# Where VectorE reads its node registers, and two moved steps on TensorE and ScalarE, in the edge loops of a two-layer graph network

## The chip, the cores and the metric

The kernel runs on one core of a Trainium2 chip. A core has TensorE (matmuls into PSUM), VectorE, ScalarE and GpSimd as compute engines, SyncE as a queue for DMAs, and 16 DMA engines. Each engine takes its instructions in order and waits on semaphores. The metric is the device time of the core in microseconds (us); the median of three runs counts.

## The reference

6250 nodes with 256 features, 106250 edges sorted by destination. Each of the two layers normalises x, cuts it at zero, computes over the edges, and adds the result to x.

```python
# layer 1: attention of 8 heads over the incoming edges of each node
q = feats @ Wq.T + bq; k = feats @ Wk.T + bk; v = feats @ Wv.T + bv      # by head
sim = sum_d(q[c] * k[r]) * scale          # per edge: c destination, r source
m = segment_max(sim, c)
p = exp(sim - m[c]); attn = p / segment_sum(p, c)[c]
agg = segment_sum(attn * v[r], c)
x = x + agg @ Wo.T + bo
# layer 2: convolution over the edges with weights from a small edge network
y0 = x0 @ lin1_w0; y1 = einsum(x1, lin1_w1)                  # per node: 64, and 3 x 64
w = silu(edge_scalars @ fc_w1) @ fc_w2                       # per edge: 4 x 64
mid0 = w_a * y0[src] * ea0
mid1 = w_b * einsum('euc,ec->eu', y1[src], ea1)
mid2 = (w_c * y0[src]) * ea1          # three axes
mid3 = (w_d * ea0) * y1[src]          # three axes
agg = segment_sum([mid0, mid1, mid2, mid3], dst)
x = x + c_s * linear(x) + c_x * linear(agg)
```

## The kernel before

Each edge loop is one block in which every engine has its own program; semaphores tie them together. The order of the work on an engine is the order of the calls in its `chunk` or `step` function. `walk` runs that function for the units of the loop: some at the head and the tail written out, the rest in a hardware loop of four units an iteration (`UNROLL = 4`).

**Attention** (`attention_edges`): 104 chunks of 8 edge tiles with 128 edges each. GpSimd gathers keys and values of the source nodes by 8 indirect DMAs a chunk (L707) into one of four buffers; a buffer is free again when VectorE has made its messages. TensorE spreads the queries over the edges (`queries`, L969). VectorE multiplies them with the keys in two halves (`multiply`, L732) and adds up by head (`add_up`, L737). The scores are turned (L982), a running maximum is taken along the edges (`run`, L753) and spread back (`spread`, L759), TensorE subtracts it (`subtract_top`, L990 and L992), ScalarE takes the exponentials (`weigh`, L882 and L886), VectorE makes the messages (`messages`, L765). TensorE sums them by destination with a selection matrix `sel` (`sums`, L1002), which ScalarE makes from the destinations by a square and a `Relu` (`far`, L872, and `near`, L878). ScalarE copies the sums out (`keep`, L891), TensorE turns them (L1010), and VectorE adds them into the node sums at a place that the data give: `sums` (L770 to L775). The first node of a half chunk lies in SBUF (`K.first`) and is read into a register of VectorE with `value_load` (L771); the addition (L774) uses it as its address. One chunk of VectorE takes in units c (products), c - 1 (maximum, messages) and c - 2 (additions). `wrap_first` (L743) is a small copy in one chunk of four.

While the loop runs, finished nodes are worked on, one tile of 128 nodes in two chunks: one chunk has `fetch`, `normalise`, `copy_mean`, the other `join`, `rectify` (two table loads on ScalarE, L907 and L908), `node_gain`, `copy_turned` (L917: copies the turned nodes, a wait for TensorE's L1037), `take` and `residual`.

**Convolution** (`convolution_edges`): 208 steps of 4 edge tiles. GpSimd gathers node rows by 4 indirect DMAs a step (L1818) into one of four buffers. TensorE runs the edge network: a small product (`hidden`, L1994), whose result ScalarE passes through `silu` (L1927), and the wide one (`weights`, L2003), two steps and one step ahead of the edges. VectorE makes the places and messages: `project` (L1844), `weigh_places` (L1849), `wide_messages` (L1858), `dot_axes` (L1871), `plain_messages` (L1865), `dot_third` (L1875), `last_message` (L1879). ScalarE multiplies two of three axes (`project_others`, L1935, 8 instructions) and makes the selection (`select`, L1945 to L1954). TensorE sums by destination (`sums`, L2015 and L2019); VectorE adds the step before into the node sums (`add`: the read at L1883, additions at L1887, L1889, L1891). Every fourth step a node tile is finished: `take` on ScalarE (L1961 to L1963), `finish` on TensorE (L2029) and VectorE (L1897).

Of the kernel before, what the change touches and what calls it, by code (L numbers as in the profile page):

```python
# [27 lines left out]
LAST_NODE = N_NODES + 16  # L28
# [6 lines left out]
TILES = 8  # L35
# [527 lines left out]
def attention_edges(nc, a, K, acc, kv_table, q_table, y_table, skip_table, dst_rows, win_rows, s_turn, S, N):  # L563
# [18 lines left out]
    with ExitStack() as ctx:  # L582
# [131 lines left out]
        def _(v):  # L714
# [52 lines left out]
                                p[:, t, :].unsqueeze(3).to_broadcast([P, HALF, HEADS, HDIM]),  # L767
                                ALU.mult).then_inc(S.msg, 1)

            def sums(c, h):  # L770
                n0 = v.value_load(K.first[0:1, bass.ds(c * TILES + h * HALF, 1)], min_val=0, max_val=LAST_NODE)  # L771
                v.wait_ge(S.agg, c + 1)
                v.wait_ge(S.sum, 2 * c + h)
                v.tensor_tensor(acc[0:ROWS, :, bass.ds(n0, W)], acc[0:ROWS, :, bass.ds(n0, W)],  # L774
                                turned[:, :, h * SPAN:h * SPAN + W], ALU.add).then_inc(S.sum, 1)  # L775
# [40 lines left out]
            def chunk(c, j, i):  # L816
                r, now, past, older = j % R, exists(c), exists(c - 1), exists(c - 2)
                k = i + j // R
                one, two = tile(c, j, i, 0), tile(c, j, i, 1)
                if two:  # L820
                    join(*two)
                if now:
                    v.wait_ge(S.kv[r], 16 * TILES * (k + 1))
                    multiply(c, 0, r)
                    add_up(c, 0, r)
                    if r == 0:
                        wrap_first(c)
                    multiply(c, 1, r)
                if past:
                    run(c - 1, (j - 1) % R, i + (j - 1) // R)  # L830
                if one:
                    normalise(one[0])
                if two:
                    node_gain(two[0])
                if older:
                    sums(c - 2, 0)
                    sums(c - 2, 1)
                if past:
                    spread(c - 1, (j - 1) % R)
                if now:  # L840
                    add_up(c, 1, r)
                if past:
                    messages(c - 1, 0, (j - 1) % R, (j - 1) % 2)
                    messages(c - 1, 1, (j - 1) % R, (j - 1) % 2)
                if two:
                    residual(two[0], two[1])
                if now and r == R - 1:
                    wrap_last(c)
# [4 lines left out]
        def _(act):  # L853
# [72 lines left out]
            def chunk(c, j, i):  # L926
# [8 lines left out]
                    rectify(two[0], two[1])  # L935
                if exists(c - 1):
                    far(c - 1, (j - 1) % 2, 1)
                if two:
                    copy_turned(two[0])
                if exists(c - 1):  # L940
                    near(c - 1, (j - 1) % 2)
                    weigh(c - 1, (j - 1) % 2)
                if one:
                    copy_mean(one[0])
# [767 lines left out]
def convolution_edges(nc, a, K, acc, y_table, skip_table, s_turn, S):  # L1712
# [18 lines left out]
    with ExitStack() as ctx:  # L1731
# [95 lines left out]
        def _(v):  # L1827
# [51 lines left out]
                v.tensor_tensor(msg[:, u, :, EMBED:EMBED + MUL], ps_w[u][:, :, P + MUL:EMBED], dot[:, :, :],  # L1879
                                ALU.mult).then_inc(S.msg, 1)  # L1880

            def add(g, u):
                n0 = v.value_load(K.first[0:1, bass.ds(g * TS, 1)], min_val=0, max_val=LAST_NODE)  # L1883
                nodes = bass.ds(n0, W)
                v.wait_ge(S.agg, g + 1)
                v.wait_ge(S.sum, 3 * g)
# [13 lines left out]
            def step(g, j, i):  # L1900
# [3 lines left out]
                if now:  # L1904
                    project(g, r, i + j // U)
                    weigh_places(g, r)
                    wide_messages(g, r)
                    dot_axes(g, r % 2)
                    plain_messages(r)
                    dot_third(g, r % 2)  # L1910
# [1 line left out]
                if n is not None:  # L1912
                    v.wait_ge(S.out, n + 1)
                if past:
                    add(g - 1, (j - 1) % 2)
                if n is not None:
                    finish(n, (j - 1) % 2)

# [69 lines left out]
        def _(pe):  # L1988
# [43 lines left out]

            def step(g, j, i):
                n = tile(g, j, i)
                if exists(g - 1, STEPS):
                    sums(g - 1, (j - 1) % U, tile(g - 2, j - 2, i) if isinstance(g, int) else i - AHEAD if j == 2 else None)
                if n is not None:
                    finish(n, (j - 1) % 2)
                if exists(g + 1, STEPS):
                    weights(g + 1, (j + 1) % 2)  # L2040
                if exists(g + 2, STEPS):
                    hidden(g + 2, (j + 2) % U, i + (j + 2) // U)

            pe.wait_ge(S.inputs, 48)
            pe.wait_ge(S.weights, 5)
# [398 lines left out]
```

## Time and profile before

| what | value |
|---|---|
| median of 3 runs | 2632.52 us (2628.66 to 2632.78) |
| the profiled execution | 2629.91 us, its span 2628.1 us |
| TensorE busy | 2143.4 us, 82% |
| VectorE busy | 2035.0 us, 77% |
| ScalarE busy | 1631.5 us, 62% |
| GpSimd busy | 1627.2 us, 62% |
| granted TensorE clock, mean | 0.918 of full |

The span has a part before the edges (to about 160 us), the attention loop (to about 1370), a short part between, and the convolution loop (from about 1440 to the end). "Idle before" is the time in which the engine did nothing ahead of an instruction, and the name behind the arrow is what ended it; "issue" means that nothing which the profile shows was waited for.

### The profile page before, as it was taken

What the parts mean: (1) busy time and instruction counts of PE and PEld (TensorE: products, weight loads), DVE (VectorE), ACT (ScalarE), POOL (GpSimd) and SP (SyncE); (2) the same over time, 40 slices, a digit from 0 to 9 for tenths busy, and PEclk for the clock granted to TensorE, in tenths of its full rate; (3) what the DMA queues carried; (4) which work ended last, traced back from release to release, by engine and by line L of the source; (5) the groups of instructions that cost most, each with busy time, mean ns of one, the idle gap of its engine ahead of it and who ended that gap; (6) DMA issues with size and microseconds to landing.
All of it is one profiled execution on the core that took longest, in us unless ns stands there. A gap on an engine that the chain in (4) does not pass through costs nothing. (4 is left out here: it accounts for less than half of the span.)

```text
span 2628.1 us, 57225 instructions
## 1 busy us (share of the span) xinstructions
PE 2143.4 (82%) x13263; PEld 1604.0 (61%) x13263; DVE 2035.0 (77%) x3897; ACT 1631.5 (62%) x5487; POOL 1627.2 (62%) x1673
## 2 busy tenths in 40 slices
PE   6966777777777777777773989999999999999997
PEld 3534455555545555555542777777777777787776
DVE  5547888888888888888873888778777878768785
ACT  2334466655566666656655777777767767667674
POOL 0137776666666666666621777767666667667672
PEclk9987999999999999999985999989888989889897
DMA  7558887777777777777732334334333334334332
GB/s 229 187 193 245 241 247 221 230 229 228 229 227 227 227 226 228 230 227 228 228 117 68 108 113 120 108 105 111 108 106 110 107 103 115 101 97 112 108 109 57
DMA packets 251841, 434.40 MB, mean 165 GB/s; under 512 B 75490, under 2 KB 164322, under 8 KB 251654
## 3 DMA queue, kind: packets, MB, share of 16 engines
q0 software_dynamic: 106496, 327.26, 43.5%
q1 hardware_dynamic: 145286, 106.48, 13.2%
q8 instruction: 21, 0.34, 0.1%
q14 instruction: 38, 0.31, 0.0%
HBM read 387.01 MB, written 46.55 MB: 165 GB/s over the span
## 5 line engine op out<-in xcount | busy, mean ns | idle before, releaser
L1818 POOL DMA_INDIRECT y_c<-y_table,idx_c x832 | 810.6, 974 | 436.6 <-issue 249.4
L707 POOL DMA_INDIRECT kv_f<-kv_table,idx_f x832 | 788.4, 948 | 387.2 <-issue 233.8
L2015 PE MATMUL ps_c_c<-sel_c,msg_c 128*128 128x144 f32 x1664 | 431.5, 343 | 91.8 <-DVE msg_c L1879 90.9
L2019 PEld LDWEIGHTS ps_c_c<-sel_c,msg_c 128*128 128x128 f32 x3328 | 479.9, 204 | 0.0
L2019 PE MATMUL ps_c_c<-sel_c,msg_c 128*128 128x36 f32 x3328 | 469.3, 268 | 0.0
L1935 ACT ACTIVATE turns_c<-y_c,ea_c 128x64 f32<-128x64 f32 x1664 | 418.8, 336 | 25.2 <-DMA y_c<-y_table,idx_c 12.1
L1002 PE MATMUL ps_p_f<-msg_f,sel_f 128*64 128x264 f32 x1664 | 359.2, 431 | 57.6 <-DVE msg_f L765 57.6
L2015 PEld LDWEIGHTS ps_c_c<-sel_c,msg_c 128*128 128x128 f32 x1664 | 271.2, 202 | 166.5 <-issue 147.2
L1002 PEld LDWEIGHTS ps_p_f<-msg_f,sel_f 128*64 128x64 f32 x1664 | 200.7, 152 | 197.5 <-DVE msg_f L765 82.6
L732 DVE TENSOR_TENSOR prod_f<-kv_f,ps_q_f 128x1024 f32<-128x1024 f32 x208 | 252.2, 1212 | 14.7 <-DMA kv_f<-kv_table,idx_f 14.5
L2003 PE MATMUL ps_w_c<-fc_c,hid_c 64*128 64x256 f32 x1664 | 257.8, 432 | 0.0
L737 DVE TENSOR_REDUCE score_f<-prod_f 128x32 f32<-128x1024 f32 x208 | 250.2, 1203 | 3.6
L969 PE MATMUL ps_q_f<-qw_f,selT_f 64*128 64x256 f32 x1664 | 230.5, 421 | 26.4 <-DVE attn_sum L725 23.1
L765 DVE TENSOR_TENSOR msg_f<-kv_f,ps_a_f 128x1024 f32<-128x1024 f32 x208 | 243.0, 1206 | 10.9 <-ACT ps_a_f L886 10.7
L1945 ACT ACTIVATE ps_sel_c<-iota,dst_rel 128x36 f32<-128x36 f32 x832 | 193.2, 277 | 71.7 <-DVE sel_c L1849 71.7
L872 ACT ACTIVATE sel_f<-iota,dst_rel 128x64 f32<-128x64 f32 x832 | 218.1, 334 | 0.0
L969 PEld LDWEIGHTS ps_q_f<-qw_f,selT_f 64*128 64x128 f32 x1664 | 166.7, 204 | 63.0 <-DVE attn_sum L725 23.5
L1858 DVE TENSOR_TENSOR msg_c<-ps_w_c,y_c 128x768 f32<-128x768 f32 x208 | 196.2, 943 | 4.2 <-PE ps_w_c L2003 3.4
L1927 ACT ACTIVATE hid_c<-ps_h_c 128x256 f32<-128x256 f32 x208 | 79.7, 383 | 165.1 <-PE ps_h_c L1994 164.9
L1994 PE MATMUL ps_h_c<-es_c,fc_c 128*128 128x256 f32 x416 | 157.3, 462 | 27.3 <-DVE w_fin_c L1835 21.8
L1871 DVE TENSOR_TENSOR dot_c<-turns_c 128x256 f32<-128x256 f32 x208 | 86.5, 416 | 116.3 <-ACT turns_c L1935 116.3
L2003 PEld LDWEIGHTS ps_w_c<-fc_c,hid_c 64*128 64x128 f32 x1664 | 155.2, 201 | 26.4 <-issue 0.9
(134 smaller groups left out, 3083.4 us busy)
## 6 DMA issues: line engine op xcount, KB each, us to landing
rows_f<-dst_rows SPq DMA_DIRECT2D x208, 64.0 KB
qw_f<-q_table SPq DMA_DIRECT2D x208, 64.0 KB
kv_f<-kv_table,idx_f POOLq DMA_INDIRECT x832
y_c<-y_table,idx_c POOLq DMA_INDIRECT x832
kv_table<-pre_o SPq DMA_DIRECT2D x50, 256.0 KB, 2.0
pre_x<-in_x SPq DMA_DIRECT2D x5, 1280.0 KB, 12.5
q_table<-pre_o SPq DMA_DIRECT2D x50, 128.0 KB, 1.9
skip_table<-pre_x SPq DMA_DIRECT2D x5, 1280.0 KB, 5.3
```

Source lines behind the costliest of these rows:

```text
L707: gp.indirect_dma_start(kv[:, r, t, :], None, kv_table, bass.IndirectOffsetOnAxis(ap=idx[:, r, t:t + 1].bitcast(U32), axis=0)).then_inc(S. ...
L732: v.tensor_tensor(prod[:, h, :, :].rearrange("p (a t) f -> p a t f", a=2), pairs(kv[:, r, :, 0:EMBED], h), ps_q[h][:, :, :].rearrange("p ( ...
L737: v.tensor_reduce(pairs(slot(r).rearrange("p (t h) -> p t h", h=HEADS), h), prod[:, h, :, :].rearrange("p (a t) (h d) -> p a t h d", a=2, ...
L765: v.tensor_tensor(msg[:, u, t, HEADS:MSG].rearrange("p t (h d) -> p t h d", d=HDIM), kv[:, r, t, EMBED:2 * EMBED].rearrange("p t (h d) -> ...
L872: ins = act.activation(sel[:, u, t, :], K.iota[:, 0:SPAN], ACT.Square, scale=-1.0, bias=K.dst_rel[:, bass.ds(c * TILES + t, 1)])
L969: mm = pe.matmul(ps_q[h][:, a_ * PAIR + t, :], selT[half, r % 2, tile * P:(tile + 1) * P], qw[half, r, :], start=True, stop=True)
L1002: mm = pe.matmul(ps_p[h * SPAN:(h + 1) * SPAN, 0:MSG], sel[:, u, h * HALF + t, :], msg[:, u, h * HALF + t, :], start=t == 0, stop=t == HAL ...
L1818: gp.indirect_dma_start(y[:, m, t, :], None, y_table, bass.IndirectOffsetOnAxis(ap=idx[:, m // 2, q:q + 1].bitcast(U32), axis=0)).then_inc ...
L1935: ins = act.activation(turns[:, r % 2, t, k, :], y[:, r, t, (1 + k) * MUL:(2 + k) * MUL], ACT.Copy, scale=ea[:, bass.ds(g * TS + t, 1), k: ...
L2003: mm = pe.matmul(ps_w[u][:, 2 * h + t, :], hid[half, u, t * P:(t + 1) * P], fc2[half, :], start=True, stop=True)
L2015: pe.matmul(ps_a[r % 2][:, 0:4 * W], msg[:, r % 2, t, 2 * P:3 * P], at[:, 0:4, :].rearrange("p k w -> p (k w)"), start=t == 0, stop=t == T ...
L2019: mm = pe.matmul(ps_a[r % 2][:, (4 + m) * W:(5 + m) * W], msg[:, r % 2, t, m * P:(m + 1) * P], at[:, 4, :], start=False, stop=t == TS - 1, ...
```

## The change

Five edits. On VectorE, in the attention loop, the two register reads of a chunk move out of `sums` and are made ahead of `run`. On VectorE, in the convolution loop, the one read moves out of `add` and is made behind `wide_messages`. On ScalarE, in the attention loop, `near` is called ahead of `copy_turned`. On TensorE, in the convolution loop, `hidden(g + 2)` is called at the head of the step, ahead of `sums(g - 1)`, instead of at its end. No arithmetic changes.

```diff
--- before.py
+++ after.py
@@ -767,8 +767,11 @@
                                 p[:, t, :].unsqueeze(3).to_broadcast([P, HALF, HEADS, HDIM]),
                                 ALU.mult).then_inc(S.msg, 1)
 
-            def sums(c, h):
-                n0 = v.value_load(K.first[0:1, bass.ds(c * TILES + h * HALF, 1)], min_val=0, max_val=LAST_NODE)
+            def first_nodes(c):
+                return [v.value_load(K.first[0:1, bass.ds(c * TILES + h * HALF, 1)], min_val=0, max_val=LAST_NODE)
+                        for h in range(2)]
+
+            def sums(c, h, n0):
                 v.wait_ge(S.agg, c + 1)
                 v.wait_ge(S.sum, 2 * c + h)
                 v.tensor_tensor(acc[0:ROWS, :, bass.ds(n0, W)], acc[0:ROWS, :, bass.ds(n0, W)],
@@ -826,6 +829,8 @@
                     if r == 0:
                         wrap_first(c)
                     multiply(c, 1, r)
+                if older:
+                    n0 = first_nodes(c - 2)
                 if past:
                     run(c - 1, (j - 1) % R, i + (j - 1) // R)
                 if one:
@@ -833,8 +838,8 @@
                 if two:
                     node_gain(two[0])
                 if older:
-                    sums(c - 2, 0)
-                    sums(c - 2, 1)
+                    sums(c - 2, 0, n0[0])
+                    sums(c - 2, 1, n0[1])
                 if past:
                     spread(c - 1, (j - 1) % R)
                 if now:
@@ -935,10 +940,11 @@
                     rectify(two[0], two[1])
                 if exists(c - 1):
                     far(c - 1, (j - 1) % 2, 1)
+                if exists(c - 1):
+                    near(c - 1, (j - 1) % 2)
                 if two:
                     copy_turned(two[0])
                 if exists(c - 1):
-                    near(c - 1, (j - 1) % 2)
                     weigh(c - 1, (j - 1) % 2)
                 if one:
                     copy_mean(one[0])
@@ -1879,8 +1885,10 @@
                 v.tensor_tensor(msg[:, u, :, EMBED:EMBED + MUL], ps_w[u][:, :, P + MUL:EMBED], dot[:, :, :],
                                 ALU.mult).then_inc(S.msg, 1)
 
-            def add(g, u):
-                n0 = v.value_load(K.first[0:1, bass.ds(g * TS, 1)], min_val=0, max_val=LAST_NODE)
+            def first_node(g):
+                return v.value_load(K.first[0:1, bass.ds(g * TS, 1)], min_val=0, max_val=LAST_NODE)
+
+            def add(g, u, n0):
                 nodes = bass.ds(n0, W)
                 v.wait_ge(S.agg, g + 1)
                 v.wait_ge(S.sum, 3 * g)
@@ -1905,6 +1913,9 @@
                     project(g, r, i + j // U)
                     weigh_places(g, r)
                     wide_messages(g, r)
+                if past:
+                    n0 = first_node(g - 1)
+                if now:
                     dot_axes(g, r % 2)
                     plain_messages(r)
                     dot_third(g, r % 2)
@@ -1912,7 +1923,7 @@
                 if n is not None:
                     v.wait_ge(S.out, n + 1)
                 if past:
-                    add(g - 1, (j - 1) % 2)
+                    add(g - 1, (j - 1) % 2, n0)
                 if n is not None:
                     finish(n, (j - 1) % 2)
 
@@ -2032,14 +2043,14 @@
 
             def step(g, j, i):
                 n = tile(g, j, i)
+                if exists(g + 2, STEPS):
+                    hidden(g + 2, (j + 2) % U, i + (j + 2) // U)
                 if exists(g - 1, STEPS):
                     sums(g - 1, (j - 1) % U, tile(g - 2, j - 2, i) if isinstance(g, int) else i - AHEAD if j == 2 else None)
                 if n is not None:
                     finish(n, (j - 1) % 2)
                 if exists(g + 1, STEPS):
                     weights(g + 1, (j + 1) % 2)
-                if exists(g + 2, STEPS):
-                    hidden(g + 2, (j + 2) % U, i + (j + 2) // U)
 
             pe.wait_ge(S.inputs, 48)
             pe.wait_ge(S.weights, 5)
```

## Rows read from the trace of the kernel before

**Rows 1.** Windows of both loops: length, busy time (instructions) per engine, clock, DMA

```profile
311.00:322.00 11.00, 8.61 (x50) 5.79 (x48) 9.15 (x14) 4.60 (x15) 8.26 (x10) 0.84 0.89 260
400.00:1300.00 900.00, 683.86 (x4069) 459.05 (x4069) 766.55 (x1223) 545.67 (x1466) 597.40 (x632) 0.94 0.78 227
...
1549.00:2600.00 1051.00, 966.28 (x6660) 809.03 (x6660) 815.91 (x1902) 759.95 (x3107) 719.28 (x741) 0.93 0.39 108
2000.26:2021.94 21.68, 19.54 (x146) 16.19 (x145) 17.52 (x42) 16.44 (x67) 15.10 (x17) 1.00 0.40 111
2021.94:2047.79 25.85, 25.21 (x147) 21.69 (x146) 17.81 (x42) 16.32 (x67) 15.62 (x17) 0.74 0.35 96
```

**Rows 2.** VectorE's groups, 400 to 1300 us: busy, mean ns, idle time before

```profile
L753 DVE TENSOR_TENSOR_SCAN ps_s_f<-win_f,ps_s_f 64x256 f32<-64x256 bf16 x79 | 53.7, 680 | 0.1
L774 DVE TENSOR_TENSOR attn_sum<-attn_sum,ps_a_f 88x120 f32 x158 | 43.6, 276 | 103.0 <-issue 53.1 <-DVE attn_sum L774 49.9
```

**Rows 3.** Timeline of an attention chunk: start, length, engine, line, idle before

```profile
1315.01 0.28 DVE L774 TENSOR_TENSOR attn_sum<-attn_sum,ps_a_f 88x120 f32 x1 [0.73 <-issue]
...
1315.95 0.28 DVE L774 TENSOR_TENSOR attn_sum<-attn_sum,ps_a_f 88x120 f32 x1 [0.67 <-DVE attn_sum L774]
...
1317.76 2.33 DVE L765 TENSOR_TENSOR msg_f<-kv_f,ps_a_f 128x1024 f32<-128x1024 f32 x2
```

**Rows 4.** Instructions of L771, 290.8 to 291.3 us: ns min/median/max, first start

```profile
L771 DVEq TENSOR_LOAD <-first x1: 304/304/304, 290.9 to 290.9; - x1
```

**Rows 5.** Timeline of VectorE, 290 to 312 us

```profile
290.14 1.21 DVE L732 TENSOR_TENSOR prod_f<-kv_f,ps_q_f 128x1024 f32<-128x1024 f32 x1
291.27 0.68 DVE L753 TENSOR_TENSOR_SCAN ps_s_f<-win_f,ps_s_f 64x256 f32<-64x256 bf16 x1
...
292.54 0.28 DVE L774 TENSOR_TENSOR attn_sum<-attn_sum,ps_a_f 88x120 f32 x1 [0.41 <-DVE attn_sum L774]
...
297.81 1.22 DVE L732 TENSOR_TENSOR prod_f<-kv_f,ps_q_f 128x1024 f32<-128x1024 f32 x1 [1.17 <-DMA kv_f<-kv_table,idx_f]
...
307.88 1.22 DVE L732 TENSOR_TENSOR prod_f<-kv_f,ps_q_f 128x1024 f32<-128x1024 f32 x1 [1.18 <-DMA kv_f<-kv_table,idx_f]
```

**Rows 6.** Timeline of two convolution steps

```profile
2005.18 0.95 DVE L1858 TENSOR_TENSOR msg_c<-ps_w_c,y_c 128x768 f32<-128x768 f32 x1
...
2007.10 0.70 PE L1994 MATMUL ps_h_c<-es_c,fc_c 128*128 128x256 f32 x2
2007.43 0.42 DVE L1879 TENSOR_TENSOR msg_c<-ps_w_c,dot_c 128x256 f32<-128x256 f32 x1
...
2008.39 0.23 DVE L1887 TENSOR_TENSOR conv_sum<-conv_sum,ps_c_c 128x72 f32 x1 [0.54 <-issue]
```

**Rows 7.** Timeline of the convolution's first steps

```profile
1516.77 0.94 POOL L1818 DMA_INDIRECT y_c<-y_table,idx_c  x1 [0.30 <-issue]
...
1517.89 0.43 DVE L1871 TENSOR_TENSOR dot_c<-turns_c 128x256 f32<-128x256 f32 x1 [0.17 <-ACT turns_c L1935]
1518.02 1.11 POOL L1818 DMA_INDIRECT y_c<-y_table,idx_c  x1 [0.30 <-issue]
...
1520.96 2.02 ACT L1935 ACTIVATE turns_c<-y_c,ea_c 128x64 f32<-128x64 f32 x8 [1.30 <-DMA y_c<-y_table,idx_c]
...
1526.15 2.02 ACT L1935 ACTIVATE turns_c<-y_c,ea_c 128x64 f32<-128x64 f32 x8 [1.32 <-DMA y_c<-y_table,idx_c]
```

**Rows 8.** Timeline of TensorE's sums in two attention chunks

```profile
1307.19 3.13 PE L1002 MATMUL ps_p_f<-msg_f,sel_f 128*64 128x264 f32 x16
...
1319.02 4.40 PE L1002 MATMUL ps_p_f<-msg_f,sel_f 128*64 128x264 f32 x16 [0.86 <-DVE msg_f L765]
```

**Rows 9.** Waits, 400 to 1300 us: in total, times, longest

```profile
ACT hT_f L917 <- PE ps_n_f L1037: 23.8, 24, 2.1
```

**Rows 10.** Timeline of the convolution's step with a node tile

```profile
2018.76 0.38 ACT L1927 ACTIVATE hid_c<-ps_h_c 128x256 f32<-128x256 f32 x1
...
2019.44 0.51 PE L2015 MATMUL ps_c_c<-sel_c,msg_c 128*128 128x144 f32 x2 [0.97 <-DVE msg_c L1879]
```

## The prediction

> **What bounds the kernel now.** I read four views in this order: the busy time by windows, VectorE's groups of instructions with the idle time before them, the timeline of one unit of each edge loop, and the length of the register reads. Two loops make up most of the span. In the windows [rows 1] no engine is full in either: in the attention loop (400 to 1300 us) VectorE is busy 766.55 of 900 us, the most of any; in the convolution loop (1549 to 2600 us) TensorE 966.28 of 1051. So the limit has to be read from waits.
>
> Attention loop: `run` (L753) is executed once per chunk, 79 times in 900 us [rows 2], so a chunk takes 900 / 79 = 11.39 us. VectorE's largest idle time stands in front of the two additions of `sums` (L774): 103.0 us [rows 2], or 1.30 us a chunk. Half is put down to "issue", half to the addition before. In [rows 3] the reader sees both in one chunk: 0.73 us ahead of the first addition, 0.67 ahead of the second. Each is a register read (L771), of which the load alone takes 304 ns [rows 4]; the register arithmetic behind it makes up the rest.
>
> GpSimd is the next limit. Early in the loop VectorE waits for the gathered rows [rows 5]: `multiply` starts at 297.81 and at 307.88, both times released by the gather, 10.07 us apart. This is what eight gathers cost, and no chunk can go below it.
>
> Convolution loop: an iteration of four steps takes 21.68 us at full clock and 25.85 where the granted clock falls to 0.74 of full on average, that is for part of the time to 1.2 GHz of 2.4 [rows 1]. VectorE idles 0.54 us ahead of `add` (L1887) [rows 6]: its last message product (L1879) starts at 2007.43, the addition at 2008.39, and the read stands between. Here too GpSimd has a pace of its own: with nothing but gathers in the way, ScalarE's products start at 1520.96 and 1526.15 [rows 7], 5.19 us apart, or 20.76 for four steps.
>
> **VectorE, attention loop.** Both reads move from ahead of their additions to behind `multiply(c, 1)`. What hides them there? VectorE's sequencer does not wait for the engine: the load of [rows 4] runs at 290.9, while `multiply` (290.14 to 291.35) executes and `run`, which stands ahead of that load in the program, is still to start at 291.27 [rows 5]. In the new place the reads follow a product that is queued behind a reduction, so about 2.2 us of work lie over two reads of some 0.7 us each. The gap ahead of the first addition becomes 0. The second still waits for the first one's completion. Its price lies between 0 and 0.41 us, the gap where the read had partly run ahead [rows 5]; I take 0.20, since that 0.41 still holds most of a read. Gain: 1.30 - 0.20 = 1.10 us a chunk.
>
> Three things are given back. In one chunk of four `wrap_first` stands between the reduction and the product, so only the product covers the reads: 1.4 us against the 1.13 from `multiply`'s start to `run`'s [rows 5], some 0.3 us, 0.08 a chunk. In chunks with `rectify` ScalarE's and TensorE's chain comes late next. `messages` starts at 1317.76 without idle time before it [rows 3], so the reduction ahead of it hides that chain now; with VectorE 1.2 us earlier the transposes and the subtraction queued behind `queries` end some 0.2 us too late: 0.11 a chunk. And at the low clock `sums` on TensorE takes 4.40 instead of 3.13 us [rows 8], which delays `keep` and all of ScalarE behind it; I let a third of these chunks lose 1 us: 0.15 a chunk. Net: 1.10 - 0.08 - 0.11 - 0.15 = 0.76 us, a chunk of 10.63, still above the gathers' 10.07. The first 14 of 104 chunks run at the gathers' pace or near it already and gain nothing: 90 x 0.76 = **68 us**. The bounds are 90 x 0.3 = 27 and, at the gathers' pace, 90 x 1.32 = 119. The DMA share would go from 0.78 to 0.78 x 11.39 / 10.63 = 0.84; the trace shows 0.89 for 11 us [rows 1], so I charge nothing.
>
> The DMA: Bandwidth & Descriptors page of the Trainium skill (Latency and other measured facts) gives a floor of about 600 ns for such a tensor load. The trace has 304 ns. By the page's figure, which would be an estimate, the two reads would take about 2.0 us, still under 2.2 in three chunks of four and 0.6 us more in the fourth: 14 us less gain. The measured duration stands.
>
> **ScalarE, attention loop.** `near` goes ahead of `copy_turned`. It fills the time in which ScalarE waits for the transposes, 23.8 us in 24 waits of 900 us [rows 9]. Both still stand ahead of `weigh`, and the projection that waits for the copy is queued behind the subtraction on TensorE anyway. At the present pace this is worth nothing; at the new one between 0 and 0.3 us in every second chunk. It is in the 0.2 us above.
>
> **VectorE, convolution loop.** The one read moves behind `wide_messages` (L1858, 0.95 us [rows 6]), with the product of L1849 running when it is reached. It is hidden; the 0.54 us go. Four times 0.54 taken from 21.68 leaves 19.5 us, less than the gathers' 20.76. So the loop becomes bound by GpSimd, and only 21.68 - 20.76 = 0.92 us of the 2.16 are cashed at full clock. But slow stretches are largely absorbed too: gathers run up to four steps ahead while TensorE is slow, and VectorE then catches up at 19.5. From 1549 to 2600 lie 46.6 iterations (those before run at the gathers' pace already): 46.6 x 20.76 = 967 us; I add 15 us for what slow stretches are not absorbed. 1051 - 982 = **69 us**. The bounds are 20 (see the ring below) and 84.
>
> The gathers' pace rests on collisions. Of four gathers one takes 1.11 us and the others 0.94 or 0.95, each with 0.30 ahead of it; the one at 1518.02 overlaps VectorE's addition at 1517.89, whose two inputs both lie in SBUF [rows 7]. The GPSIMD Engine Reference page of the Trainium skill (the table's row on SBUF interfaces) says that GpSimd shares them with VectorE and contends with its instructions of two SBUF inputs. The trace agrees in this pair. If faster VectorE steps met fewer gathers, the pace would fall to 4 x 1.25 us and the gain would grow by about 35 us; if more, it would shrink by as much. I keep the measured 5.19.
>
> **TensorE, convolution loop.** `hidden` (0.70 us [rows 6]) is issued ahead of `sums` instead of behind `weights`: it runs one step earlier, so ScalarE's `silu` no longer waits for it. Nothing is saved on TensorE. What is added is a wait: `hidden(g + 2)` needs `silu(g + 1)`, and `sums`, `finish` and `weights` are queued behind. After the step with `finish`, `silu` ends at 2018.76 + 0.38 = 2019.14 and `sums` starts at 2019.44 [rows 10]; with `hidden` between, it would start near 2019.9, 0.4 us late. VectorE asks for those sums only at the end of its next step, about 4.4 us after 2019.3; 0.45 + 2.95 us of TensorE come before that, leaving roughly 0.7 us. I cost the move at 0 at full clock, and count the low clock, where that slack is gone, among the 15 us. The load of `es` is one step deeper in demand, with four buffers: nothing.
>
> **Sum.** The profiled execution took 2629.9 us (span 2628.1). 68 + 69 = 137 us less is 2493. The median of the three runs is 2.6 us above that execution, so I predict **2495 us**.
>
> **Rivals.**
> Gathers bind everywhere: attention also falls to 10.07 a chunk. For it: VectorE would need only 0.5 us more a chunk. Against: the chunk is then bound by several chains at once. 2632 - 119 - 84 = 2430 us. Chance 0.08.
> TensorE's ring takes the convolution's gain: `silu`, `hidden`, `sums`, `add` miss the 0.7 us of slack in most steps. For it: TensorE works 19.54 of 21.68 us [rows 1]. Against: its inputs come early in three steps of four. Gain 20 instead of 69: 2544 us. Chance 0.17.
> ScalarE's chain takes most of attention's gain, 27 instead of 68: 2536 us. For it: two table loads lie in that chain. Chance 0.12.
> Slower: the read cannot run while a vector instruction is queued and holds everything behind it until the engine is empty. Then both reads in attention stand open at 1.4 instead of 1.30 us (+10 us), and the one in the convolution behind a product at 0.54 + 0.3 us in 208 steps (+62): 2705 us. It decides as soon as a read starts only after the product ahead has ended. Against: [rows 4, 5]. Chance 0.05.
> The reads stay where they were in the built program, or the freed time is refilled at once: 2632 us. Chance 0.03.
> The forecast keeps 0.55.
>
> **Range and chances.** 2445 to 2565 us takes in the forecast with its bounds, the ring and ScalarE's chain; what is left out is 0.08 + 0.05 + 0.03 and some 0.04 of tails. About 0.2%, 5 us, is what a measurement of this kernel tells from no change. Faster: 0.55 + 0.08 + 0.17 + 0.12 less a little for a mix of both chains, 0.91; same 0.04; slower 0.05.
>
> **What would show it.** VectorE's idle ahead of the first L774 and of L1887 near 0 (moved lines, same operations), 0.2 us ahead of the second L774. The register loads running while `multiply` and `wide_messages` run. Chunks of about 10.6 us; convolution iterations of 20.8 at full clock, with GpSimd's gaps at 0.30 us and ScalarE's products released by the gather. No wait of `silu` for `hidden`. A loop that stays at 21.7, or an idle time behind L1858, would make the prediction wrong; so would a new wait of VectorE for TensorE's sums.

## The result and the profile after

The changed kernel takes 2417.76 us (median of 4 runs, 2414.03 to 2418.63), the kernel before beside it 2630.59 (2621.26 to 2632.78). The ratio is 0.9194, with an interval of 0.917 to 0.9219: 212.8 us less, where 137 were forecast. The time lies 27 us below the range's lower end. The profiled execution took 2417.47 us, with a span of 2415.6.

Where the time went is read first from windows that reach from the first to the last instruction of one kind in each loop: `run` (L753) in attention, the wide message (L1858 before, L1864 after) in the convolution. First the kernel before, then the changed one, whose second row is the steady part of attention and whose last is one iteration of four steps in the convolution; the columns are those of [rows 1].

```profile
212.20:1368.80 1156.60, 879.48 (x5181) 588.21 (x5181) 984.43 (x1538) 679.28 (x1849) 767.40 (x811) 0.93 0.78 226
1444.30:2603.30 1159.00, 1067.16 (x7389) 892.05 (x7387) 908.47 (x2115) 842.75 (x3454) 798.77 (x823) 0.93 0.39 107
```

```profile
215.40:1269.30 1053.90, 824.48 (x5181) 565.50 (x5181) 977.89 (x1537) 680.83 (x1849) 765.41 (x810) 0.98 0.84 248
400.00:1200.00 800.00, 628.49 (x4024) 433.13 (x4021) 753.15 (x1213) 539.02 (x1447) 591.55 (x626) 1.00 0.86 254
1342.70:2393.70 1051.00, 972.66 (x7412) 847.31 (x7412) 904.79 (x2115) 826.76 (x3451) 796.69 (x823) 1.00 0.43 118
1991.53:2011.78 20.25, 19.01 (x147) 16.56 (x146) 17.48 (x42) 16.35 (x69) 15.38 (x17) 1.00 0.42 117
```

Attention gave 1156.6 - 1053.9 = 102.7 us (forecast 68), the convolution 1159.0 - 1051.0 = 108.0 (forecast 69), all else 1.8. In attention VectorE and ScalarE do the same work in the same busy time: 984.43 and 977.89 us, 679.28 and 680.83. The idle time between went. A second thing is new: the clock. It was 0.93 in both loops and is now 0.98 in attention and 1.00 in the whole convolution, so TensorE's busy time there fell from 1067.16 to 972.66 us with the same matmuls (7,389 and 7,412 in the records).

The reads are where the forecast put them. Instructions of L771 (the second read of the chunk of 807 us) and of L1889 at the step of 2001 us (ns, first and last start):

```profile
L771 DVEq TENSOR_LOAD <-first x1: 320/320/320, 807.2 to 807.2; - x1
...
L1889 DVEq TENSOR_LOAD <-first x1: 308/308/308, 2000.9 to 2000.9; - x1
```

VectorE's timeline around the first, and its groups from 400 to 1200 us, which answer to [rows 2, 3]:

```profile
806.24 1.22 DVE L737 TENSOR_REDUCE score_f<-prod_f 128x32 f32<-128x1024 f32 x1
807.37 1.21 DVE L732 TENSOR_TENSOR prod_f<-kv_f,ps_q_f 128x1024 f32<-128x1024 f32 x1
...
818.68 0.69 DVE L753 TENSOR_TENSOR_SCAN ps_s_f<-win_f,ps_s_f 64x256 f32<-64x256 bf16 x1 [0.32 <-issue]
```

```profile
L765 DVE TENSOR_TENSOR msg_f<-kv_f,ps_a_f 128x1024 f32<-128x1024 f32 x156 | 181.9, 1203 | 0.0
L753 DVE TENSOR_TENSOR_SCAN ps_s_f<-win_f,ps_s_f 64x256 f32<-64x256 bf16 x78 | 53.1, 681 | 6.4 <-issue 6.4
L777 DVE TENSOR_TENSOR attn_sum<-attn_sum,ps_a_f 88x120 f32 x158 | 43.2, 273 | 15.2 <-DVE attn_sum L777 8.1
```

This load, the chunk's second, starts at 807.2, while the reduction (806.24 to 807.46) runs and the product behind it is still queued. The idle time ahead of the additions (L777) fell from 103.0 us in 900 to 15.2 in 800. What is left ahead of `run` (L753) is 0.32 us in one chunk of four, the one with `wrap_first`.

In the convolution, from 1500 to 2350 us, the groups and then the waits (total, times, longest):

```profile
L1864 DVE TENSOR_TENSOR msg_c<-ps_w_c,y_c 128x768 f32<-128x768 f32 x167 | 157.8, 945 | 0.0
...
L1895 DVE TENSOR_TENSOR conv_sum<-conv_sum,ps_c_c 128x72 f32 x168 | 37.4, 222 | 0.0
...
L1938 ACT ACTIVATE hid_c<-ps_h_c 128x256 f32<-128x256 f32 x168 | 63.7, 379 | 0.0
```

```profile
POOL y_c L1824 <- issue: 190.1, 624, 0.3
PEld ps_h_c L2005 <- ACT hid_c L1938: 124.0, 168, 1.3
ACT turns_c L1946 <- DMA y_c<-y_table,idx_c: 121.3, 124, 1.6
```

Nothing stands ahead of the addition (L1895) any more, where [rows 6] had 0.54 us. ScalarE's products wait for the gathers instead, 124 times in 167 steps, and GpSimd's own waits are almost only its 0.3 us between two gathers. This is the bound that was forecast. `silu` (L1938) waits for `hidden` no more; in exchange `hidden` waits for `silu` in every step, 124.0 us in these 850, and no addition of VectorE comes late by it.

### The profile page after: what moved, and what is told of

Read it like the earlier page. It is cut to its first block and busy times, and to the rows that moved or that the text cites. A ratio compares the mean times of both kernels' runs of the same rounds, so it can differ in the third digit from the quotient of the medians.

```text
span 2415.6 us, 57271 instructions
## 1 busy us (share of the span) xinstructions
PE 1988.5 (82%) x13263; PEld 1531.3 (63%) x13263; DVE 2024.7 (84%) x3897; ACT 1618.0 (67%) x5487; POOL 1623.1 (67%) x1673
## 5 line engine op out<-in xcount | busy, mean ns | idle before, releaser
L2030 PEld LDWEIGHTS ps_c_c<-sel_c,msg_c 128*128 128x128 f32 x3328 | 448.1, 192 | 0.0
L2030 PE MATMUL ps_c_c<-sel_c,msg_c 128*128 128x36 f32 x3328 | 443.3, 258 | 0.0
L2026 PE MATMUL ps_c_c<-sel_c,msg_c 128*128 128x144 f32 x1664 | 398.5, 321 | 4.6 <-DVE msg_c L1885 4.6
L1008 PE MATMUL ps_p_f<-msg_f,sel_f 128*64 128x264 f32 x1664 | 331.5, 400 | 41.0 <-DVE msg_f L765 41.0
L1008 PEld LDWEIGHTS ps_p_f<-msg_f,sel_f 128*64 128x64 f32 x1664 | 187.8, 139 | 161.9 <-DVE msg_f L765 66.6
L2026 PEld LDWEIGHTS ps_c_c<-sel_c,msg_c 128*128 128x128 f32 x1664 | 265.5, 192 | 29.1 <-issue 15.1
L975 PE MATMUL ps_q_f<-qw_f,selT_f 64*128 64x256 f32 x1664 | 218.0, 403 | 27.0 <-DVE attn_sum L725 23.1
L2014 PE MATMUL ps_w_c<-fc_c,hid_c 64*128 64x256 f32 x1664 | 236.9, 404 | 0.0
L1864 DVE TENSOR_TENSOR msg_c<-ps_w_c,y_c 128x768 f32<-128x768 f32 x208 | 196.5, 945 | 3.5 <-PE ps_w_c L2014 3.5
L2005 PEld LDWEIGHTS ps_h_c<-es_c,fc_c 128*128 128x128 f32 x416 | 62.5, 189 | 184.7 <-ACT hid_c L1938 160.7
L988 PE MATMUL ps_s_f<-ident,score_f 128*64 128x128 f32 x312 | 51.4, 274 | 154.9 <-DVE score_f L737 127.7
L2014 PEld LDWEIGHTS ps_w_c<-fc_c,hid_c 64*128 64x128 f32 x1664 | 143.9, 187 | 22.8 <-issue 1.0
```

Source lines behind the costliest of these rows:

```text
L975: mm = pe.matmul(ps_q[h][:, a_ * PAIR + t, :], selT[half, r % 2, tile * P:(tile + 1) * P], qw[half, r, :], start=True, stop=True)
L1008: mm = pe.matmul(ps_p[h * SPAN:(h + 1) * SPAN, 0:MSG], sel[:, u, h * HALF + t, :], msg[:, u, h * HALF + t, :], start=t == 0, stop=t == HAL ...
L2005: pe.matmul(ps_h[:, 0:2 * P], fc1[:, :], es[:, r, :], start=True, stop=True).then_inc(S.hid, 1)
L2014: mm = pe.matmul(ps_w[u][:, 2 * h + t, :], hid[half, u, t * P:(t + 1) * P], fc2[half, :], start=True, stop=True)
L2026: pe.matmul(ps_a[r % 2][:, 0:4 * W], msg[:, r % 2, t, 2 * P:3 * P], at[:, 0:4, :].rearrange("p k w -> p (k w)"), start=t == 0, stop=t == T ...
L2030: mm = pe.matmul(ps_a[r % 2][:, (4 + m) * W:(5 + m) * W], msg[:, r % 2, t, m * P:(m + 1) * P], at[:, 4, :], start=False, stop=t == TS - 1, ...
```

## The experiments

For each run the two windows above are compared. "Chunk" is the mean over 80 chunks, "four steps" the mean over 180 steps of the convolution. The kernel before took 2638.48, 2627.1 and 2630.83 us (medians of 7, 7 and 9 runs) in the three groups of runs: the reads, the orders, the additions in PSUM and the fewer gathers; the doubled reads, the convolution's added matmul and the two versions with both cures; the last two. The changed kernel was timed in none of them, so a difference of some 10 us between times of different groups says little by itself; the windows and groups of the profiles carry such readings.

**The parts by themselves.** One kernel has only VectorE's reads moved, the other only the two orders, on ScalarE and TensorE.

```diff
 # reads alone = the changed kernel with
-                if exists(c - 1):
-                    near(c - 1, (j - 1) % 2)
                 if two:
                     copy_turned(two[0])
                 if exists(c - 1):
+                    near(c - 1, (j - 1) % 2)
                     weigh(c - 1, (j - 1) % 2)
 # and hidden(g + 2) back behind weights(g + 1)
 # orders alone = the kernel before with these two edits the other way round
```

> Only the register reads of VectorE are moved, in both loops; ScalarE's and TensorE's orders are those of before. Theory A (the reads made nearly all of the 213 us, the two orders little): attention loses what near ahead of copy_turned hides, 0.3 us in every second chunk or 52 x 0.3 = 15 us, the convolution stays at the gathers' pace of about 20.4 us per four steps; time near 2435 us, and the granted clock stays at 1.00 in both loops. Theory B (TensorE's earlier hidden product keeps the convolution off its slow stretches): the clock falls again in the convolution as it did before, every five iterations, and the loop costs 30 to 60 us more; 2465 to 2495 us.

> Only ScalarE's and TensorE's orders are changed; the register reads stay ahead of their additions. Theory A: VectorE's gaps of 1.30 us a chunk and 0.54 us a step stand, so nothing of the full-clock time is gained: 2610 to 2632 us, a chunk 11.3 us, four steps 21.7 us at full clock. Theory B (the order on TensorE alone lifts the clock): the slow stretches of the convolution vanish, 40 us less, 2590 us, with four steps still at 21.7.

Reads alone: 2438.09 us, ratio 0.9263 (0.9199 to 0.9327), near the 2435 of theory A. Orders alone: 2602.77 us (2584.15 to 2617.74), ratio 0.9878 (0.979 to 0.9965), between both theories. First the windows of the reads alone and VectorE's group of messages from 400 to 1200 us, then the windows of the orders alone:

```profile
214.40:1290.80 1076.40, 841.07 (x5181) 576.15 (x5181) 983.24 (x1538) 678.16 (x1849) 765.54 (x810) 0.97 0.81 243
...
1364.20:2409.70 1045.50, 1004.10 (x7412) 833.84 (x7410) 903.99 (x2114) 843.03 (x3450) 791.04 (x823) 1.00 0.42 119
...
L765 DVE TENSOR_TENSOR msg_f<-kv_f,ps_a_f 128x1024 f32<-128x1024 f32 x152 | 178.1, 1211 | 19.1 <-ACT ps_a_f L891 17.5
```

```profile
213.90:1369.00 1155.10, 881.10 (x5181) 589.95 (x5181) 985.22 (x1537) 683.97 (x1849) 765.40 (x810) 0.94 0.77 226
1444.70:2578.80 1134.10, 1036.30 (x7406) 879.39 (x7406) 905.94 (x2115) 829.69 (x3454) 799.25 (x823) 0.96 0.39 110
```

The reads carry nearly all, and they alone lift the convolution's clock to 1.00. The orders depend on the reads. In attention, `near` ahead of `copy_turned` is worth nothing alone (1156.6 to 1155.1) and 22.5 us with the reads moved (1076.4 to 1053.9): without it VectorE's messages wait 17.5 us in 800 for ScalarE, with it 0.0. Only some 9 us of the 22.5 are there at full clock, where four chunks take 41.29 us without it and 40.96 with it; the rest comes with more time at the low clock, 0.97 on average instead of 0.98. In the convolution it is the other way. `hidden` moved forward alone takes 1159.0 to 1134.1; four steps at full clock take 21.71 us against 21.72, so it only made the slow stretches shorter: 100 us of this window are at the low clock, 152 were before. With the reads moved there are none left, and it costs 5.5 us (1045.5 to 1051.0): 93 of 732 gathers (those of 183 steps) take over 1 us with it, 67 without. The 5.5 us rest on one profile each.

**Collisions of gathers.** VectorE's two additions of `dot_axes` (L1877) and `dot_third` (L1881) read both inputs from SBUF. Here `project` (L1850) and the first addition write into PSUM instead, into a part of the edge weights' bank that is free once the wide messages are made, so each addition reads one input there.

```diff
+            def free(u):
+                return ps_w[u][:, :, P:P + MUL]
-    v.tensor_tensor(turns[:, r % 2, :, 0, :], y1[:, :, 0, :], ...
+    v.tensor_tensor(free(r % 2), y1[:, :, 0, :], ...
-    v.tensor_tensor(dot, turns[:, u, :, 0, :], turns[:, u, :, 1, :], ALU.add)
+    v.tensor_tensor(free(u), free(u), turns[:, u, :, 1, :], ALU.add)
-    v.tensor_tensor(dot, dot, turns[:, u, :, 2, :], ALU.add)
+    v.tensor_tensor(dot, free(u), turns[:, u, :, 2, :], ALU.add)
 # the wide messages go first, and project waits for them (semaphore wide)
```

> The changed kernel, with the two additions of VectorE that read two SBUF tensors in the convolution reading one of them from PSUM (the product of the first axis and the first sum lie in a consumed part of ps_w), and the wide messages made first. If these additions are what holds a gather up (1.0 to 1.3 us instead of 0.95), the long gathers vanish, the mean of a gather in the convolution falls from 966 to about 948 ns and four steps go from 20.33 to 16 x 1.25 = 20.05 us: 52 x 0.28 = 15 us less, 2403 us. If the long gathers have another cause (DMA rings, waits), their mean stays at 966 and the time at 2418.

2399.68 us, ratio 0.9111 (0.905 to 0.9173), 18 us below the changed kernel (another group of runs; the window of the convolution is 19.3 us shorter). Its window of the convolution and GpSimd's gathers, then the gathers of the changed kernel, both from 1500 to 2350 us:

```profile
1342.00:2373.70 1031.70, 965.29 (x7406) 850.47 (x7406) 908.36 (x2114) 840.73 (x3445) 778.07 (x823) 1.00 0.43 121
...
L1824 POOL DMA_INDIRECT y_c<-y_table,idx_c x681 | 644.0, 946 | 207.5 <-issue 199.0 <-DMA idx_c<-in_src_line 8.5
```

```profile
L1824 POOL DMA_INDIRECT y_c<-y_table,idx_c x670 | 647.2, 966 | 204.1 <-issue 190.1 <-DVE msg_c L1885 8.8 <-DMA idx_c<-in_src_line 5.2
```

A gather takes 946 ns instead of 966, and none of this window takes over 1 us. The edit also changes VectorE's order, but the trace of the changed kernel tells the two apart: each of its 112 gathers of over 1 us, the loop's first left out, overlaps one of these two additions, and of the 489 that overlap none not one is long. Four steps take 19.99 us instead of 20.33. This is 16 x (0.946 + 0.30) = 19.9 us: the gathers' pace with nothing in their way. The GPSIMD Engine Reference page of the Trainium skill (Specifications, the row on SBUF interfaces) says that such instructions of VectorE contend with GpSimd; by that rule, this run agrees.

**What binds each loop.** Attention makes 7 gathers of 8 and the convolution 3 of 4: this kernel leaves out one tile in each chunk and step, whose rows are zeros.

```diff
-    for t in range(TILES):          # attention's gathers
+    for t in range(TILES - 1):
-    for t in range(TS):             # the convolution's
+    for t in range(TS - 1):
```

> The changed kernel with 7 of 8 gathers in attention and 3 of 4 in the convolution (the last tile of each group keeps zeros). If the attention loop is bound by VectorE now and only the convolution by the gathers: a chunk stays at 10.24 us, and four steps fall from 20.33 to VectorE's and TensorE's own 19.5 us, 43 us less in all: 2375 us. If attention is bound by the gathers too, a chunk falls below 10.0 us and the time below 2350. If the convolution is bound by TensorE's ring, nothing moves: 2418.

2342.9 us, one run, where 2375 were expected. Its windows:

```profile
210.30:1263.60 1053.30, 829.62 (x5181) 567.42 (x5181) 978.15 (x1538) 682.71 (x1849) 670.36 (x709) 0.98 0.76 223
1337.10:2320.00 982.90, 964.50 (x7401) 846.30 (x7402) 883.28 (x2114) 829.39 (x3454) 591.84 (x616) 1.00 0.35 99
```

Attention stays at 1053.3 us (its first chunks are faster, the later ones take 10.33 us instead of 10.24): an eighth less to gather brings it nothing as a whole, so neither GpSimd nor the DMA binds it. VectorE, busy for 753 of the 800 us from 400 to 1200 in the changed kernel, does. The convolution falls by 68 us, and four steps to 19.15. So the gathers bind it, and VectorE and the rest would need 19.15, where 19.5 were forecast.

**How much a product hides.** Both reads of attention are made twice: four reads behind `multiply(c, 1)`.

```diff
                 if older:
+                    first_nodes(c - 2)
                     n0 = first_nodes(c - 2)
```

> The changed kernel with both reads of an attention chunk made twice at their new place: four reads, of some 0.7 us each with their register arithmetic. If a reduction and a product cover them (2.2 us), 2.8 us of reads stand out by about 0.6 us in three chunks of four, ahead of the running maximum, and by 0.3 + 1.4 us in the fourth: 104 x 0.85 = 88 us more, 2506 us; the mean idle time ahead of L753 goes from 0.08 to about 0.9 us. If the sequencer runs further ahead than that, nothing is to be seen: 2418 us.

2520.85 us, ratio 0.9583 (0.9527 to 0.964), 103 us above the changed kernel. VectorE's group of `run` from 400 to 1200 us, then the window of attention:

```profile
L753 DVE TENSOR_TENSOR_SCAN ps_s_f<-win_f,ps_s_f 64x256 f32<-64x256 bf16 x70 | 48.1, 686 | 58.9 <-issue 54.9 <-PE ps_s_f L989 3.9
...
213.40:1371.60 1158.20, 900.24 (x5181) 601.52 (x5181) 990.29 (x1537) 681.77 (x1849) 766.09 (x811) 0.91 0.77 225
```

The idle time ahead of `run` is 58.9 / 70 = 0.84 us a chunk, against 6.4 / 78 = 0.08 in the changed kernel. Two more reads of 0.7 us expose 0.76 of their 1.4 us; the other half was still under cover. A cover of 2.2 us in three chunks of four and of 1.2 in the fourth would expose 0.75 x 0.6 + 0.25 x 1.6 = 0.85 us a chunk, so the 0.84 agree with the forecast's cover. The whole costs more: 104.3 / 104 = 1.00 us a chunk, and the clock fell to 0.91; what the clock has of it was not measured apart.

**The clock by itself.** To the kernel *before* a useless matmul is added in each step of the convolution: half of the product in `hidden` once more, into a free part of its PSUM bank. Nothing waits for its result, and it adds 0.35 us of work to TensorE.

```diff
+    pe.matmul(ps_h[:, 2 * P:3 * P], fc1[:, :], es[:, r, 0:P], start=True, stop=True)
     pe.matmul(ps_h[:, 0:2 * P], fc1[:, :], es[:, r, :], start=True, stop=True).then_inc(S.hid, 1)
```

> The kernel before with one more TensorE product in each convolution step: half of the small product of the edge network (0.35 us) is made a second time into an unused part of its bank, just ahead of the real one. It only adds work. Theory A (TensorE's clock falls in the convolution because the engine does too little in some stretches, and the 4.2 us that a slow stretch costs an iteration of four steps are part of what the change won): the clock goes to 1.00 in the loop, four steps stay at 21.7 us at full clock, the ten slow stretches vanish and the kernel with more work is faster by some 30 to 40 us, 2590 to 2600 us. Theory B (the slow stretches have nothing to do with how full TensorE is): the clock stays near 0.93 in the loop, and the time is the same or up to 15 us longer, since the added work lies in idle time.

2581.57 us, ratio 0.9816 (0.9772 to 0.9861): more work, and 1.8% faster, by more than the 30 to 40 us expected. Its window of the convolution, and a slow stretch of the kernel before without the added work:

```profile
1445.60:2556.80 1111.20, 1047.82 (x7817) 879.50 (x7816) 904.01 (x2114) 843.48 (x3453) 798.37 (x823) 1.00 0.39 112
```

```profile
1636.10:1649.70 13.60, 13.60 (x57) 11.45 (x56) 9.85 (x22) 6.38 (x28) 10.47 (x11) 0.50 0.45 128
```

The clock is 1.00 throughout, TensorE's busy time falls from 1067.16 to 1047.82 us with 428 matmuls more in the records, and the loop falls from 1159.0 to 1111.2. Four steps take 21.69 us throughout, as before at full clock. So in the kernel before, stretches like the second row, at 1.2 GHz of 2.4 with TensorE busy all the time, cost 48 us in this loop. In the 20.1 us ahead of that stretch TensorE was busy for 17.97, with no gap above 1 us. The TensorE: Matmul & The Clock Gate page of the Trainium skill (Part 1, on what is happening) has it as "the default state is throttled, and activity releases the throttle"; in this loop the run agrees.

**Both cures together.** The kernel with additions in PSUM, and attention's reads split: one behind each `multiply`, so that none stands open in the chunk with `wrap_first`. Then the same with `hidden` back at the end of the step.

```diff
                     multiply(c, 0, r)
+                if older:
+                    n0 = [first_node(c - 2, 0)]
 ...
                     multiply(c, 1, r)
                 if older:
-                    n0 = first_nodes(c - 2)
+                    n0.append(first_node(c - 2, 1))
```

> The version with the additions through PSUM, and in attention the read for the first half made behind the first product and the read for the second half behind the second, so that each has a product of 1.2 us over it, in the chunk with the small copy too. The 0.32 us ahead of the running maximum in one chunk of four should vanish: 26 x 0.32 = 8 us less than the 2400 us of that version, 2391 us. If that gap is hidden by something else that is late as well, 2400.

> As the last, with TensorE's small product back at the end of the step, behind the wide one. With the reads out of the way its early place was worth nothing in the runs before (the convolution from its first to its last wide message took 1051.0 us with it and 1045.5 without), because the sums then wait for silu. So 0 to 6 us less than with it: 2385 to 2391 us. If the early place is needed to keep the clock up, the clock falls in the convolution and the time rises by 30 us or more.

2397.32 us (0.9115, 0.9074 to 0.9156) and 2400.65 (0.9128, 0.9081 to 0.9174), where 2391 and 2385 to 2391 were expected. The split brings nothing clear beyond the 2399.68 us of the additions alone. VectorE's group of `run` from 400 to 1200 us and the same chunk of two neighbouring iterations in the first kernel show why:

```profile
L753 DVE TENSOR_TENSOR_SCAN ps_s_f<-win_f,ps_s_f 64x256 f32<-64x256 bf16 x78 | 53.0, 679 | 0.0
...
516.70:526.40 9.70, 7.67 (x52) 5.46 (x53) 9.29 (x16) 8.12 (x25) 7.26 (x9) 1.00 0.83 262
557.20:568.30 11.10, 9.42 (x57) 6.71 (x55) 9.44 (x16) 8.34 (x25) 7.06 (x8) 0.87 0.84 259
```

The last 0.32 us ahead of `run` are gone, and four chunks take 40.55 us at full clock instead of 40.96. But in one iteration of three or four the clock falls in one chunk, which takes 11.1 instead of 9.7 us, and the mean is 40.96 again. `hidden` late costs nothing that can be measured with the collisions gone: four steps take 19.99 us with `hidden` late and 19.97 with it early. The window is 9 us longer (1040.4 to 1031.3) by a single slow stretch, its clock 0.98:

```profile
1338.60:2379.00 1040.40, 1007.89 (x7407) 846.94 (x7403) 906.20 (x2114) 851.14 (x3445) 777.92 (x823) 0.98 0.42 120
```

**Work added for the clock.** A useless matmul in attention, of 256 columns, behind the sums of each chunk: once on the split kernel, and once on the kernel before together with the one of the convolution.

```diff
+            def again():
+                pe.matmul(ps_a[:, 0:EMBED], K.ident[:, :], w[:, 0, :, :]..., start=True, stop=True)
                     sums(c - 2, j % 2, 1)
+                    again()
```

> The version with the additions through PSUM and the reads split, and one more TensorE product in each attention chunk: the identity times a constant of 256 columns (about 0.7 us) into a part of ps_a that nobody reads before it is written anew, where TensorE otherwise waits some 2 us for the scores. It only adds work. In the version without it one iteration in three had a chunk at a mean clock of 0.88 that took 11.12 instead of 9.77 us, which ate the 0.4 us that the split reads won an iteration. If the clock falls there because TensorE does too little, it stays at 1.00 now, four chunks take 40.55 us throughout instead of 40.96, and the loop's first 15 chunks are at full clock too: 10 to 20 us less than 2397, 2380 us. If it does not, the time is 2397 or, where the product delays the turned scores, above.

> The kernel before with that product in attention and the half product in the convolution: nothing is moved, only work added, in both loops. The convolution should take what it took with its added product alone (1111 us from first to last wide message). In attention the slow stretches cost little at VectorE's pace of before, 45.6 us per four chunks against 45.2 at full clock, so the added product wins at most 9 us: 2572 us, against 2582 with the convolution's alone, at a clock near 1.00. If the product stands in the way, 2590.

2389.66 us (0.9077, 0.9051 to 0.9102), the fastest version here and 28 us below the changed kernel, where 2380 were expected; and 2581.21 us (0.9807, 0.9773 to 0.984), no better than the run with the convolution's alone. First the windows of the former, then attention's window of the latter:

```profile
213.50:1260.60 1047.10, 894.00 (x5389) 600.21 (x5390) 975.82 (x1538) 681.20 (x1851) 765.74 (x810) 0.98 0.83 249
...
400.00:1200.00 800.00, 684.65 (x4228) 461.93 (x4226) 759.25 (x1221) 545.24 (x1464) 596.69 (x632) 1.00 0.85 256
```

```profile
213.00:1369.90 1156.90, 923.37 (x5389) 611.61 (x5390) 983.08 (x1537) 682.04 (x1851) 765.91 (x811) 0.95 0.77 226
```

On the new kernel the clock is 1.00 from 400 us on, and the 40.55 us hold throughout: 1053.1 to 1047.1. In the old attention loop the same matmul lifts the clock only from 0.93 to 0.95, and the loop takes 1156.9 us as before. The gain that the expectation gave to it did not come. So the clock decides in the convolution of the kernel before, and hardly in its attention, where four chunks take 45.6 us on average and 45.2 at full clock.

## Why the prediction was right in kind and too small

**Reads hidden: right.** Both loads run while earlier vector instructions execute, the slower rival (2705 us) is out, and so is the one in which nothing moves. The floor of 600 ns that the DMA: Bandwidth & Descriptors page of the Trainium skill (Latency and other measured facts) has for a tensor load does not hold here either: 320 and 308 ns. The gap behind the first addition is 15.2 / 79 = 0.19 us a chunk; 0.20 was forecast. The price of the chunk with `wrap_first` is 0.32 us, or 0.08 a chunk, as forecast.

**Attention's two other charges: wrong.** A chunk takes 10.24 us, not 10.63. Of the 1.15 us gained, 1.02 are the reads' net (1.10 - 0.08). The 0.11 us for ScalarE's and TensorE's chain was not paid: messages wait 0.0 us. The chunk at 811 us shows the slack:

```profile
810.71 1.19 DVE L737 TENSOR_REDUCE score_f<-prod_f 128x32 f32<-128x1024 f32 x1
810.84 0.44 PE L998 MATMUL ps_a_f<-minus_f,top_f 128*128 128x64 f32 x2
811.31 0.22 ACT L887 ACTIVATE msg_f<-ps_a_f 128x64 f32<-128x64 f32 x1
811.82 2.33 DVE L765 TENSOR_TENSOR msg_f<-kv_f,ps_a_f 128x1024 f32<-128x1024 f32 x2
```

The subtraction ends at 811.28, ScalarE's first weighing at 811.53, and VectorE's reduction only at about 811.9. That it fits is owed to `near`, which the forecast costed "between 0 and 0.3 us in every second chunk" and let vanish in the 0.20: without it the loop takes 22.5 us more, 0.25 a chunk, by way of the low clock for more than half. The 0.15 us for the low clock was not paid either, as there is none from 340 to 1261 us. Of the remaining 0.13 us a chunk some 0.09 are the slow stretches of the kernel before, which went as well: its chunks take 11.39 us on average and 45.2 / 4 = 11.30 at full clock. The other 0.04 no run takes apart. In all (1.15 - 0.76) x 90 = 35 us.

**Convolution bound by the gathers: right in kind; its pace and the clock wrong.** With fewer gathers it runs faster, with nothing else taken away. The pace was 20.33 us, not 20.76: 0.43 x 46.6 = 20 us. The forecast took 5.19 us a step from a stretch in which one gather of four collided; over the whole loop it is one of eight (93 of 732). The trace of the kernel before had one of seven (109 of 739) in the same steps, so this could be read ahead of the change. The forecast had named it and priced it at up to 35 us. With the 15 us below that is 35 of the 39 us by which the loop's gain was missed; the rest lies in part in the steps ahead of the forecast's window. The gain of 108 us lies above even the forecast's upper bound of 84, since that bound used the same pace.

**The step that failed most is the clock.** The forecast took slow stretches as given: 15 us "for what slow stretches are not absorbed", and 0.15 us a chunk. In its window of the convolution they came to 1051 - 46.6 x 21.68 = 41 us, of which it counted 26 as gained, because VectorE catches up after them. It asked whether the gathers could run ahead through them, and not whether the change would remove them. It did, and the reads alone do it in the convolution (clock 1.00 there too): with less idle time between its matmuls TensorE works 19.01 of 20.25 us where it worked 19.54 of 21.68 [rows 1], and the loop stays at 2.4 GHz from end to end. The run with added work prices this apart from everything else: 48 of the loop's 108 us. The rest is the step at full clock: 1111.2 - 1051.0 = 60 us.

So the 76 us that were missed (212.8 - 137) divide in the forecast's own terms like this: 15 + 90 x 0.15 = 28.5 for slow stretches that it still charged, 90 x 0.09 = 8 for those of attention that it did not see go, 20 for the gathers' pace, 90 x 0.11 = 10 for the chain of ScalarE and TensorE, and some 9 that these terms leave over.

**`hidden` moved: right that it is worth nothing at full clock.** TensorE's ring, the heaviest rival, did not come about: VectorE waits nowhere for the sums. The effects of the move go by way of the clock (25 us on the old reads, one profile each) and perhaps of the collisions (5.5 us the other way).

**Rivals.** "Gathers bind everywhere" gave 2430 us, near the time, and is wrong as a mechanism: attention at 10.24 us a chunk is above the gathers' 10.07, and fewer gathers left it unchanged. Its time came close by luck, since it left out the charges.

**Open.** Why the first chunks stay at a low clock with the added matmul as well; whether `hidden` costs its 5.5 us with the changed kernel's collisions; what would lift the clock of the old attention loop.

## What to carry to other kernels

Here a register read at the head of a dependent addition stood open for nearly its whole length; put behind long instructions that are already queued, it cost nothing up to the length of what was queued: two reads of 0.7 us under about 2.2 us of vector work. Doubling the reads measures how much more would fit. Where the granted clock is below full, don't take the slow stretches as a fixed loss: ask whether the change closes TensorE's gaps, and price the clock by adding a useless matmul to the kernel *before*, as far as it lifts the clock there: it did in the convolution, and hardly in attention. An order edit that is worth nothing at the old pace can carry 20 us at the new one, so cost each edit at the pace that the others make.

## What was not expected of the hardware

More work made the kernel faster: 0.35 us of useless matmul in each of 208 steps took 46 us off (2627.1 to 2581.57), since the granted clock of the loop rose from 0.93 to 1.00. A gather on GpSimd takes 946 ns with VectorE's additions reading one input from PSUM, and over 1 us in 93 of 732 cases with both inputs in SBUF; moving the inputs away took 18 us off. And taking out 0.1 us a chunk in attention brought nothing until the clock was held up as well: about one chunk in thirteen fell to 0.87 and took 1.4 us longer.
